# Attention weights loaded in tokenization's tail, and a third order of work in attention

## The diff under test

The attention weights, tables and some small tiles now live in the memory of tokenization's ring, and the large ones are loaded as its slots are used for the last time. All seven slots are filled at the start without waiting for the biases. In attention each engine's list is reordered: all six query and key units with the first head pair's scores and the values come early in the pass, the two gates and the dispatch of rows come at its end, and the banks and waits follow from that. The three blocks are made without GpSimd's drain, and the tables of the experts' search are loaded ahead of the marking of empty rows. The diff without the declarations of tiles:

```diff
 
...
+class AttentionWeights:
...
+        self.qk_in, self.others_in = (ctx.enter_context(nc.semaphore(name)) for name in ("qk_weights_in", "weights_in"))
+        self.wqk, self.cos_t = part(0, 0, 2 * NP, 3, 128), part(0, 18 * NP * 128 // 3, 2, N)
+        self.sin_t, self.wo = part(2, 0, 2, 2, N), part(2, 4 * N, NP, E + D)
+        self.wv = part(3, 0, 3, H * DV + E)
+        self.mask = part(3, 3 * (H * DV + E), H, WIDE)
+        self.wg = part(3, 3 * (H * DV + E) + H * WIDE, 2, 3, 128)
...
+    def load_after(self, sp, a, s):
+        if s == 1:
+            self.load(sp, a, "Wqk", self.wqk, self.qk_in)
+            self.load(sp, a, "c_cos", self.cos_t, self.qk_in)
+        elif s == 2:
+            self.load(sp, a, "c_sin", self.sin_t, self.qk_in)
+            self.load(sp, a, "Wo", self.wo[:, :, E:], self.others_in)
+        elif s == 3:
+            self.load(sp, a, "Wv", self.wv[:, :, 0:H * DV], self.others_in)
+        elif s == 4:
+            self.load(sp, a, "c_mask", self.mask, self.others_in)
+        elif s == 5:
+            self.load(sp, a, "Wg", self.wg, self.others_in)
...
-        block = ctx.enter_context(nc.Block())
+        block = ctx.enter_context(nc.Block(no_gpsimd_drain=True))
...
             load(0, 0)
             sp.dma_start(ident[:], a["c_ident"]).then_inc(const_in, 16)
             sp.dma_start(halves[:], a["c_halves"]).then_inc(const_in, 16)
-            load(1, 1)
-            load(2, 2)
-            load(3, 3)
+            for s in range(1, RING):
+                load(s, s)
 
             sp.wait_ge(bias_kept, 16)
             for s in range(RING):
                 load_bias(s, s)
-                if s >= 4:
...
             for s in range(RING):
                 store_rooted(ROUNDS - 1, s)
+                early.load_after(sp, a, s)
...
-        QK_SLOT, G_SLOT = (0, 1, 0, 1, 1, 0), (0, 1)
-
-        qk_weights_in, weights_in = sem("qk_weights_in"), sem("weights_in")
+        QK_SLOT, V_SLOT, G_SLOT = (0, 1, 0, 1, 0, 1), (1, 0), (0, 1)
...
             load_x(0, 0)
-            for t, name in qk_loads:
-                load_flat(t, name, qk_weights_in)
...
                 sp.dma_start(dst, src).then_inc(plan_in, 16)
+            sp.wait_ge(ends_ready, 1)
+            first.load_tables(sp, a)
             mark_empty(sp, range(0, E // 2))
 
             sp.wait_ge(pairs_planned, 1)
             first.load_weights(sp, a, groups, 0)
-            first.load_tables(sp, a)
             sp.wait_ge(filled, 16 * (E + 1))
             sp.wait_ge(rows_out, 64 * PAIRS)
...
                 if n == 0:
                     if later(p):
-                        pe.wait_ge(qk_straight, p * 6)
+                        pe.wait_ge(g_gated, p * 2 - 1)
                 elif n == 1:
                     if later(p):
                         pe.wait_ge(g_gated, p * 2)
-                elif n < 4:
-                    pe.wait_ge(qk_straight, p * 6 + (n - 1))
+                elif n == 2:
+                    pe.wait_ge(qk_straight, p * 6 + 1)
+                elif n == 3:
+                    pe.wait_ge(qk_straight, p * 6 + 2)
                 elif n == 4:
-                    pe.wait_ge(v_copied, p * 2 + 2)
-                else:
-                    pe.wait_ge(g_gated, p * 2 + 1)
+                    pe.wait_ge(qk_straight, p * 6 + 3)
+                elif n == 5:
+                    pe.wait_ge(v_copied, p * 2 + 1)
...
-                bank = pj[i]
-                pe.wait_ge(qk_straight, p * 6 + (3 + i))
+                bank = pj[V_SLOT[i]]
+                if i == 0:
+                    pe.wait_ge(qk_straight, p * 6 + 4)
+                else:
...
                 if part == 0:
-                    pe.wait_ge(v_copied, p * 2 + 1)
+                    pe.wait_ge(v_copied, p * 2 + 2)
                 else:
-                    pe.wait_ge(qk_straight, p * 6 + 5)
+                    pe.wait_ge(qk_straight, p * 6 + 6)
...
                 pe.wait_ge(s_decayed, p * 6 + (2 * hp + 2))
                 if hp:
                     pe.wait_ge(o_copied, p * 3 + hp)
-                elif later(p):
-                    pe.wait_ge(stats_read, p)
+                else:
+                    pe.wait_ge(v_copied, p * 2 + 2)
+                    if later(p):
+                        pe.wait_ge(stats_read, p)
...
             def pair(r, par):
                 p = r * 2 + par
                 now, gated, added, routed = live(p), live(p - 1), live(p - 2), live(p - 3)
-                if now:
-                    pe.wait_ge(x_in[par], r * 16 + 16)
-                    project(p, par, 0, True)
                 if gated:
                     scores(p - 1, 1 - par, 2, 0)
                 if now:
-                    project(p, par, 1, False)
+                    pe.wait_ge(x_in[par], r * 16 + 16)
+                    project(p, par, 0, False)
                 if added:
                     project_out(p - 2, par, 0)
+                if now:
+                    project(p, par, 1, True)
                 if gated:
                     scores(p - 1, 1 - par, 2, 1)
                 if now:
                     project(p, par, 2, False)
-                if gated:
-                    outputs(p - 1, 2)
                 if added:
                     project_out(p - 2, par, 1)
                 if now:
                     project(p, par, 3, True)
                     scores(p, par, 0, 0)
+                if gated:
+                    outputs(p - 1, 2)
+                if now:
+                    project(p, par, 4, False)
                     if not later(p):
                         pe.wait_ge(weights_in, ALL_IN)
                         fold_switch()
-                    values(p, par, 0, False)
+                    values(p, par, 0, True)
+                    scores(p, par, 0, 1)
+                    values(p, par, 1, False)
+                if gated:
+                    group_statistics(p - 1)
                 if routed:
                     prefix(p - 3)
-                if gated:
-                    group_statistics(p - 1)
                 if now:
-                    values(p, par, 1, True)
-                    scores(p, par, 0, 1)
-                    gates(p, par, 0, False)
-                    project(p, par, 4, True)
+                    project(p, par, 5, True)
                     scores(p, par, 1, 0)
                     outputs(p, 0)
-                    project(p, par, 5, True)
+                    gates(p, par, 0, True)
                     scores(p, par, 1, 1)
-                    gates(p, par, 1, True)
+                    gates(p, par, 1, False)
                     outputs(p, 1)
...
             def pair(r, par):
                 p = r * 2 + par
                 now, gated, added, routed = live(p), live(p - 1), live(p - 2), live(p - 3)
+                if routed:
+                    exponentiate(p - 3, 1 - par)
                 if now:
                     swap(p, 0)
                     swap(p, 1)
+                    swap(p, 2)
+                    swap(p, 3)
+                    swap(p, 4)
                 if gated:
                     copy_outputs(p - 1, 1 - par, 2)
                 if now:
-                    swap(p, 2)
-                if routed:
-                    exponentiate(p - 3, 1 - par)
-                if now:
-                    swap(p, 3)
                     copy_values(p, 0)
                     copy_values(p, 1)
-                    half_tanh(p, par, 0)
-                    swap(p, 4)
                     swap(p, 5)
                     copy_outputs(p, par, 0)
                 if gated:
                     normalize_outputs(p - 1, 1 - par, 0)
                 if now:
-                    half_tanh(p, par, 1)
+                    half_tanh(p, par, 0)
                 if gated:
                     normalize_outputs(p - 1, 1 - par, 1)
                 if now:
+                    half_tanh(p, par, 1)
                     copy_outputs(p, par, 1)
...
                 if gated:
                     scale_logits(r - 1 + par, p - 1, 1 - par)
                 if now:
+                    rotate(p, par, 0)
                     turn(p, 1)
-                    rotate(p, par, 0)
                     rotate(p, par, 1)
                     turn(p, 2)
                     rotate(p, par, 2)
                     turn(p, 3)
                     rotate(p, par, 3)
+                    turn(p, 4)
+                    turn(p, 5)
+                    rotate(p, par, 4)
+                    rotate(p, par, 5)
                 if routed:
                     dispatch(p - 3, 1 - par)
-                if now:
-                    turn(p, 4)
-                    rotate(p, par, 4)
-                    turn(p, 5)
-                    rotate(p, par, 5)
...
             def pair(r, par):
                 p = r * 2 + par
                 now, gated, added, routed = live(p), live(p - 1), live(p - 2), live(p - 3)
+                if routed:
+                    shift_logits(p - 3, 1 - par)
                 if gated:
```

(121 more changed lines are left out.)

6 lines of the change are left out of this document (removed).

## What the kernel has to compute

```python
# x (64 images, 3, 224, 224); 196 tokens of width 192 per image; fp32 throughout
decoded = einsum('bcnp,nfp->bcnf', x_patched, decode_weights) + decode_biases
h = einsum('bcnf,nc->bnf', decoded, merge_weights) + merge_biases      # tokenize

y = layernorm(h)                                                       # attention
Q, K = xpos(y @ Wq, +1), xpos(y @ Wk, -1)          # 6 heads of 128, rotary with decay
V = y @ Wv                                         # 6 heads of 64
out = einsum('bhij,bjhv->bihv', Q @ K.T * DQK**-0.5 * decay_mask, V)
g = group_norm(out over 64 channels x tokens) * gn_weight + gn_bias
h = h + (g * silu(y @ Wg)) @ Wo

xf = layernorm(h).reshape(-1, 192)                                     # experts
probs = softmax(xf @ switch_w + switch_b)          # 8 experts, top 1
capacity = int(1.25 * N / 8)                       # per expert, the most probable tokens
o = gelu(xf @ w1[e] + b1[e]) @ w2[e] + b2[e]
h = h + where(kept, o, xf) * prob_max
```

## Where the time went without the edit

| | |
|---|---|
| median of 3 runs | 1932.57 us |
| the profiled execution | 1931.93 us, span 1930.0 us, mean granted clock 0.956 |
| busy | TensorE 1798.4 us (93%), VectorE 1407.0 (73%), GpSimd 1005.0 (52%), ScalarE 739.0 (38%) |
| tokenization, attention, experts | about 0 to 240, 250 to 1437, 1437 to 1930 us |
| TensorE busy, 400 to 1200 us | 789.2 of 800 us |
| one pass of attention | 35.83 us (a step of the chain at 621.36 comes again at 657.19) |
| `turn`, `rotate` on GpSimd (L1051, L1059) | 1849 and 1853 ns each, six of each per pass |
| `swap` on ScalarE (L964), `straighten` on VectorE (L1133) | 823 and 969 ns each |

### Profiler output for the unedited kernel

The page is one execution under the profiler, slowest core; times in us unless marked ns, Lnnn a source line. Parts: engine busy times, 40 slices in busy tenths (PEclk is TensorE's granted clock), DMA queues, the critical chain, the costliest instruction groups (busy, mean ns, idle before and its releaser), DMA issues.

```text
span 1930.0 us, 35904 instructions
## 1 busy us (share of the span) xinstructions
PE 1798.4 (93%) x12250; PEld 1249.4 (65%) x12250; DVE 1407.0 (73%) x4210; ACT 739.0 (38%) x1800; POOL 1005.0 (52%) x702
## 2 busy tenths in 40 slices
PE   6878779999999999999999999999938999999998
PEld 3444446666666666666666666666627888888887
DVE  6888825777778778778777778777765777576664
ACT  4666613332333333333333333333313443444444
POOL 0000047677777777777776777777731222254442
PEclk9777779999999999999999999999978999999999
DMA  8999740000000000000000000000026565578765
GB/s 342 411 392 392 287 130 22 24 31 28 28 31 28 29 31 28 29 31 29 28 31 28 28 31 28 29 31 28 25 58 231 182 198 180 181 235 249 222 211 183
DMA packets 134836, 228.64 MB, mean 118 GB/s; under 512 B 35472, under 2 KB 103065, under 8 KB 134528
## 3 DMA queue, kind: packets, MB, share of 16 engines
q1 hardware_dynamic: 118704, 204.48, 31.2%
q0 software_dynamic: 14592, 20.88, 3.3%
q10 hardware_dynamic: 1360, 1.00, 0.2%
HBM read 181.11 MB, written 36.59 MB: 113 GB/s over the span
## 4 chain that ended last, share of the span: by engine, by line
PE 72%; DVE 9%; issue 2%; SPq 1%; DMA 1%; POOL 1%; ACT 0%; ACTq 0%; DVEq 0%; POOLq 0%
PE pj L770 19%; PE pj L778 10%; PE ffn_o L1712 10%; PE s_bank L840 8%; PE m_bank L874 7%; PE ffn_h L1695 7%; PE o_bank L854 5%; PE ffn_h L1699 4%; DVE att_rot L1133 3%; DVE prob L1261 2%; DVE att_lst L1231 2%; PE ffn_x L1683 1%; DVE att_row L1234 1%; POOL att_rot L1059 0%; DMA att_sin_t<-in_c_sin 0%
## 5 line engine op out<-in xcount | busy, mean ns | idle before, releaser
L1051 POOL TENSOR_TENSOR att_swapped<-att_swapped,att_sin_t 128x784 f32<-128x784 f32 x192 | 355.0, 1849 | 411.0 <-ACT att_swapped L964 410.2
L1059 POOL TENSOR_TENSOR att_rot<-att_rot,att_swapped 128x784 f32<-128x784 f32 x192 | 355.6, 1853 | 66.0 <-DVE att_rot L1133 60.5
L770 PE MATMUL pj<-att_x,att_wqk 128*128 128x392 f32 x768 | 299.5, 513 | 10.3 <-DMA att_sin_t<-in_c_sin 10.3
L964 ACT ACTIVATE att_swapped<-pj 128x784 f32<-128x784 f32 x192 | 158.0, 823 | 374.9 <-PE pj L778 293.4
L840 PEld LDWEIGHTS s_bank<-att_rot 64*128 64x128 f32 (+1 forms) x3072 | 211.6, 162 | 60.2 <-issue 9.5
L1808 POOL DMA_INDIRECT out<-ffn_y,ffn_token x105 | 106.1, 1010 | 256.2 <-DVE ffn_y L1558 240.0
L1782 ACT ACTIVATE xT<-ffn_h,xT 128x256 f32<-128x256 f32 (+1 forms) x342 | 130.7, 459 | 260.5 <-PE ffn_h L1699 259.4
L1143 DVE TENSOR_TENSOR att_sm<-s_bank,att_mask 128x528 f32<-128x528 f32 x192 | 135.7, 707 | 119.8 <-PE s_bank L840 112.9
L840 PE MATMUL s_bank<-att_rot 64*128 64x196 f32 (+1 forms) x3072 | 211.3, 276 | 5.4 <-POOL att_rot L1059 5.4
L1712 PE MATMUL ffn_o<-xT 128*128 128x192 f32 x1260 | 215.5, 327 | 0.1
L1133 DVE TENSOR_TENSOR att_rot<-pj,att_cos_t 128x784 f32<-128x784 f32 x192 | 186.0, 969 | 39.2 <-ACT att_swapped L964 37.8
(11 more groups left out here) (192 smaller groups left out, 2729.9 us busy)
## 6 DMA issues: line engine op xcount, KB each, us to landing
tok_patches<-in_patches SPq DMA_DIRECT2D x98, 768.0 KB, 7.3
xT<-in_w SPq DMA_DIRECT2D x114, 576.0 KB
att_x<-xT SPq DMA_DIRECT2D x32, 392.0 KB, 2.8
h_rows<-tok_hs SPq DMA_DIRECT2D x98, 96.5 KB, 6.7
xT<-dispatched SPq DMA_DIRECT2D x48, 196.0 KB, 2.5
att_hres<-h_rows SPq DMA_DIRECT2D x32, 193.0 KB
xT<-in_b SPq DMA_DIRECT2D x57, 96.0 KB
ffn_fix_rows<-dispatched SPq DMA_DIRECT2D x24, 196.0 KB, 2.6
```

The source lines that it names most:

```text
L770: ins = pe.matmul(out(side), lhs(side, slice(0, 128), 1 - side, side), rhs(side, slice(0, 128), 1 - side, side), start=first, stop=not first)
L964: act.activation(swapped[:, n % 2].rearrange("p t i n -> p t (i n)"), pj[QK_SLOT[n]][:, ::-1, 0:2 * N], ACT.Copy).then_inc(qk_swapped, 1)
L1051: pool.tensor_tensor(swapped[:, n % 2], swapped[:, n % 2], sin_t[:, n % 2].unsqueeze(2).broadcast_to([128, 2, 2, N]), ALU.mult).then_inc(q ...
L1059: pool.tensor_tensor(dst, dst, swapped[:, n % 2], ALU.add).then_inc(qk_rotated, 1)
```

## A guess before measuring

TensorE's fixed list was taken to bound attention. From 1932.6 us, 18 (attention's pairs), 5.5 (attention's start) and 3 (kernel's start) were subtracted, giving 1906 us, range 1890 to 1922.

## Measured

Run time went up by 4.0%.

The changed kernel took 2010.11 us (median of 4 runs, 2008.67 to 2011.7) against 1932.71 us: a ratio of 1.0405, 95% interval 1.0392 to 1.0417. It became slower by 4%, where a gain of 1.4% had been forecast.

What follows compares the result with a forecast made beforehand.

Steps and rivals of the forecast that it cites:

- That TensorE bounds attention with one wait of 0.39 us a pass: In attention, TensorE's fixed list takes 35.83 us a pair; its only repeated wait, for VectorE's bank release, is about 0.39 us.
- 7 of 25 us: In attention, 0.79 us a pair makes 25 us over 32 pairs; 18 were counted, as new waits were likely.
- That the wait goes: At the second values product, unit 3's bank has 4.3 us against 2 us needed, so the 0.39 us wait should go.
- The time of VectorE's own list: In attention, only unit 3's copy and multiply on VectorE were given a time, 2 us.
- The loop through GpSimd: Behind unit 5, three 1.85 us operations; 1.5 us more would stall each pair 0.8 us, ending at 1945 us; slower: 0.07.
- 0.4 us a pass from two fewer changes of the kind of product: In TensorE's attention list, 16 changes of product kind a pair instead of 18, about 0.2 us each, save 0.4 us.
- The edges: Tables loaded in tokenization's tail save 5.5 us before attention; loading all seven slots at once saves about 3 us at start.
- The missing GpSimd drains: GpSimd's drains, left out by the change, were counted as nothing.

## Review

### Why the prediction was wrong

The main cause of the 77 us: the new order of attention made each pass 38.19 us long where it had been 35.83 us. It did so in two ways. TensorE waited 1.15 us a pass for a projection bank, because a score block stood too late in its list; and two small VectorE products of the group norm, 0.17 us each before, stood still for 1.73 and 1.77 us beside GpSimd's rotations, in a loop through four engines that had become longer than TensorE's list. Two moves of one step each took the time back. With the second image's scores of the first head pair put ahead of the first values product the changed kernel took 1979.07 us; with GpSimd's rotation of unit 4 put into the gap ahead of unit 5's `turn`, which frees one of the two products, it took 1972.72 us; with both it took 1935.12 us, the time before but for a quarter of a per cent. The other half of the change, at the edges of the stages (early weight loads, seven slots filled at once, early search tables, no GpSimd drains), has no part in the loss: with it alone the kernel took 1933.0 us, 1.0008 times the time before (0.9999 to 1.0018).

- **That TensorE bounds attention with one wait of 0.39 us a pass** was right of the kernel before. It was taken for a property of the kernel, and it was one of the order: the lists of VectorE, ScalarE and GpSimd fitted in beside TensorE's. In the changed kernel TensorE is idle for 2.68 us a pass. For new waits the prediction had kept back 7 of 25 us.

- **That the wait goes, since unit 3's bank now has 4.3 us of other work behind it,** was right of unit 3 and missed unit 4. The second values product needs the bank that unit 4's straightening frees. Straightening writes unit 4 where the first head pair's queries lie, so it waits for both of that pair's score blocks, and the second block had been put between the two values products, right ahead of the one that needs the bank. The straightening, 0.98 us with its starting and signalling, cannot hide: TensorE waits 1.15 us in every pass. The bank was followed; the second place that the same instruction touches was not. Moving that score block one step ahead removed the wait, 1.03 us of the pass and 31 us of the kernel.

- **The time of VectorE's own list** stood in no term of the sum beyond the 2 us of unit 3's copy and multiplication; the rest was put at nothing, and no reason was given. Durations there depend on what runs beside them. Here a VectorE product of two operands in SBUF stood still while GpSimd worked through a tensor operation: the group norm's two small products, 0.17 us each before, took 1.73 and 1.77 us and ended within 0.03 us of the end of GpSimd's rotations. The kernel before was spared that in this place by its dispatch, which GpSimd was issuing at just that time; the change moved the dispatch to the pass's end and put unit 5's `turn` and two rotations in its stead. The page SBUF — State Buffer of the Trainium skill states it in the section "Who interferes with whom": a VectorE instruction with two SBUF inputs contends with a GpSimd instruction that reads SBUF. This trace agrees, with the times just named; `decay`, one of whose inputs is in PSUM, took 0.70 us in either kernel. It could have been read ahead of the change: in the trace of the kernel before three routing products of 128x32 elements took 1.22 to 1.63 us beside GpSimd's steps, and 0.18 to 0.21 us in the changed kernel, where they stand at another place. One of them, 1.65 us long, lay in VectorE's list ahead of the very straightening for which TensorE waited its 0.39 us, so by the trace that wait too came in part from such a stall; no run took it out.

- **The loop through GpSimd** had been named as the strongest danger, at 1945 us: three steps of 1.85 us behind unit 5 against 7.55 us of TensorE's work. (Its own terms, 0.8 us in each of 32 pairs on top of the lost gain, come to some 1950 us.) The engine was right, the loop was another. TensorE did not wait in the loop that was named: the rotations ended at 627.86 us and the third head pair's scores began at 629.61 us. Those three steps mattered by what they did to VectorE. And behind the slow scales come normalization, gate, slots and then the dispatch, 5.5 us, now straight ahead of the next pass's first `turn`; the chain closes in 38.19 us. The dispatch stood in no term of the sum.

- **The first explanation after the result**, that any shortening of the loop through scales, gate, slots and dispatch gives the time back, fell too. With the slots of the dispatched rows computed earlier, the dispatch no longer waited, and the kernel took 2055.49 us; with the scales computed right behind the reciprocal roots, 2050.96 us. Both moves put standing products ahead of unit 5's straightening, and TensorE's next scores waited 2.1 to 2.3 us for them. They showed that the stall goes with GpSimd's work and its price with what follows it.

- **0.4 us a pass from two fewer changes of the kind of product** (full-height, half-height, output), at 0.2 us each, did not show. TensorE's busy time per pass was 35.35 us before, 35.51 us in the changed kernel and 35.43 us with the rotation moved, with the same TensorE list. A score block's 0.91 us behind one kind of product and 1.11 us behind the other had been read rightly, but in the new list the score block that starts behind a wait took 1.18 us. Of the 0.79 us a pass that were counted on, this half did not come and the other, the wait of 0.39 us, was replaced by longer ones.

- **The edges, forecast as 5.5 us gained where attention starts and 3 us at the kernel's start**, were wrong in sign. At the start the bias rows, a few kilobytes, now queue behind six transfers of patches: TensorE waits 20.3 us for them against 15.5 us. By then all slots are full, and the DMA engines run dry at about 20 us. With the first loads as before TensorE's first wait was 15.5 us again, and the changed kernel took 2005.65 us (one run). At the stage's end the last store of rows, issued 5.0 us later, was followed by the barrier 7.4 us after and not 2.2 us. Weight loads lie ahead of that store; that they cause these 5 us was not tried alone. Behind the barrier TensorE waits 3.8 us for VectorE's clearing of tiles, where it had waited 9.2 us for the tables. The sum is a first projection 4.75 us later.

- **The missing GpSimd drains, counted as nothing,** most likely gave the edges' loss back: from the end of the last scatter's instruction to the end of the span it was 5.9 us before and is 1.6 us in the changed kernel, 4.3 of the experts' 5.2 us. No run put one drain back.

The kernel with both moves has a pass 0.15 us shorter than the kernel before, and its time is 0.25% longer (0.15 to 0.34%). By the two traces attention starts 4.0 us later and takes 1208.4 us against 1204.2 us, although 31 passes at 0.15 us should have saved 4.7 us; so its first and last passes together take some 9 us more. The experts take 5.2 us less. Why the first and last passes are longer in the new order stays open.

### What to carry to other kernels

When lists of several engines are reordered, follow each moved instruction to everything that it reads and writes, not only to the buffer that the move was made for: here a bank was given 4.3 us and the rotated tile behind it none. Take durations of small VectorE products from the place where they will stand: here those with both operands in SBUF lasted until the GpSimd tensor operation beside them was over, so keep chains of them beside GpSimd's DMA issues or its gaps. A small product that takes 1.6 us in the trace of before, where its like takes 0.2 us, is the sign to look for. And when an engine seems to have a gap, put its independent work there first (the rotation of unit 4, 5.8 us of gap, 37 us of kernel) before anything is moved to the end of the list, since the end of a list is the beginning of the next pass.

### What the runs showed of the hardware that had not been expected

- A product of 128x6 elements, 0.17 us by itself, took up to 1.86 us beside a GpSimd tensor operation; so did a scalar_tensor_tensor of 128x10 elements with both tensors in SBUF (1.75 us against 0.17). Beside GpSimd's issue of indirect transfers the products took 0.17 us.
- In the two kernels whose TensorE waits 2.1 to 2.3 us at one place of each pass, the mean granted clock from 400 to 1400 us was 0.97 to 0.98 where it is 1.00 in the changed kernel, between its two levels of 1.2 and 2.4 GHz, and TensorE's busy time per pass rose from 35.5 to 36.7 and 36.8 us: the wait cost more than its own length. With waits of 1.15 us and less the mean clock was 1.00.
- The first bias rows, 2.2 KB, were issued at 14.1 us in both kernels; TensorE could use them at about 15.5 us with three transfers of 768 KB issued ahead of them on the same queue behind the first, and at 20.3 us with six.
